# A decoder block on one core: the loop's score maxima split into two bf16 parts on GpSimd instead of VectorE

**Trace summary.** The page is one execution under the profiler, slowest core; times in us unless marked ns, Lnnn a source line. Parts: engine busy times, 40 slices in busy tenths (PEclk is TensorE's granted clock), DMA queues, the critical chain, the costliest instruction groups (busy, mean ns, idle before and its releaser), DMA issues.

```text
span 198.3 us, 5130 instructions
## 1 busy us (share of the span) xinstructions
PE 182.0 (92%) x1844; PEld 148.3 (75%) x1844; DVE 145.9 (74%) x426; ACT 107.8 (54%) x232; POOL 91.2 (46%) x144
## 2 busy tenths in 40 slices
PE   5899868989988998997999889999999999999993
PEld 2467536878876886885777668888888888888883
DVE  7599668689987887999899686976547555555554
ACT  8666575677767777675666776332263322232220
POOL 7344653654212224666767757294333333344200
PEclk9999999999999999999999999999999999999999
DMA  4825877665357765766764580000000001000001
GB/s 101 245 61 134 184 189 163 137 139 117 90 120 164 165 142 111 157 122 131 162 169 143 149 267 4 0 3 0 2 3 0 0 1 55 0 0 0 0 3 53
DMA packets 32850, 18.27 MB, mean 92 GB/s; under 512 B 22754, under 2 KB 31146, under 8 KB 32826
## 3 DMA queue, kind: packets, MB, share of 16 engines
q1 hardware_dynamic: 32682, 17.88, 38.3%
q10 hardware_dynamic: 144, 0.07, 0.1%
HBM read 11.35 MB, written 5.77 MB: 86 GB/s over the span
## 4 chain that ended last, share of the span: by engine, by line
PE 47%; DMA 27%; DVE 11%; SPq 7%; issue 4%; ACT 1%; POOL 1%; DVEq 0%; ACTq 0%; POOLq 0%
DMA scratch<-parts_x 13%; DMA scratch<-parts 10%; PE bank_t L515 6%; PE bank_r L515 6%; SPq L312 6%; DMA k_rows<-scratch 4%; PE bank_a L501 4%; PE bank_b L501 4%; PE bank_b L503 4%; PE bank_a L503 4%; PE bank_a L502 4%; PE bank_b L502 4%; PE bank_r L471 2%; DVE xn L827 2%; PE bank_a L433 2%
## 5 line engine op out<-in xcount | busy, mean ns | idle before, releaser
L835 DVE TENSOR_REDUCE neg_max<-bank_a 128x4 f32<-128x512 f32 x64 | 43.4, 685 | 9.7 <-PE bank_a L433 5.0
L767 ACT ACTIVATE probs<-bank_b 128x512 f32<-128x512 f32 x64 | 38.0, 594 | 9.7 <-PE bank_b L450 9.5
L433 PE MATMUL bank_a<-k_rows,q_rows 96*128 96x128 bf16 x256 | 24.7, 220 | 4.9 <-DMA k_rows<-scratch 4.2
L711 ACT ACTIVATE silu_sb<-bank_a 128x512 f32<-128x512 f32 x16 | 9.6, 598 | 33.7 <-PE bank_a L503 33.7
L1164 POOL TENSOR_SCALAR_AFFINE_SELECT probs<-probs 128x512 f32<-128x512 f32 x32 | 20.3, 638 | 11.2 <-ACT probs L767 11.1
L433 PEld LDWEIGHTS bank_a<-k_rows,q_rows 96*128 96x128 bf16 x256 | 17.0, 99 | 10.6 <-DMA k_rows<-scratch 6.8
L450 PE MATMUL bank_b<-q_rows,k_rows 96*128 96x128 bf16 x256 | 24.7, 219 | 0.2 <-DMA q_rows<-shift 0.2
L450 PEld LDWEIGHTS bank_b<-q_rows,k_rows 96*128 96x128 bf16 x256 | 18.3, 98 | 4.9 <-DMA q_rows<-shift 1.0
L1130 POOL TENSOR_SCALAR w_hi<-w_sb 128x512 fp32r<-128x512 f32 x14 | 8.6, 617 | 28.8 <-PE bank_b L503 28.6
L950 DVE TENSOR_TENSOR hid<-bank_a,silu_sb 128x512 f32<-128x512 f32 x16 | 11.0, 689 | 10.6 <-ACT silu_sb L711 10.5
L950 DVE TENSOR_TENSOR hid<-bank_b,silu_sb 128x512 f32<-128x512 f32 x16 | 11.1, 691 | 10.5 <-ACT silu_sb L711 10.5
(11 more groups left out here) (155 smaller groups left out, 414.6 us busy)
## 6 DMA issues: line engine op xcount, KB each, us to landing
q_rows<-scratch SPq DMA_DIRECT2D x16, 192.0 KB, 3.8
k_rows<-scratch SPq DMA_DIRECT2D x16, 192.0 KB, 4.3
w_sb<-in_L_ffn_w_dram SPq DMA_DIRECT2D x12, 256.0 KB, 3.4
scratch<-parts SPq DMA_DIRECT2D x8, 320.0 KB, 4.0
scratch<-parts_x SPq DMA_DIRECT2D x8, 320.0 KB, 4.5
q_rows<-fresh_rows SPq DMA_DIRECT2D x8, 72.0 KB
ctx_sb<-in_ctx_dram SPq DMA_DIRECT2D x1, 512.0 KB, 4.4
res<-in_x_dram SPq DMA_DIRECT2D x1, 256.0 KB, 3.4
```

Source lines behind the costliest of these rows:

```text
L433: mm = pe.matmul(bank[:, j * P:(j + 1) * P], q_rows[:, b, h, :], k_rows[:, b, h, :], start=(n < NB or j == 0), stop=(n < NB), skip_group_c ...
L711: act.activation(silu_sb[:, c, :], up_banks[c][0][:, :], ACT.Silu).then_inc(silu_done, 1)
L767: act.activation(probs[:, u % PR, :], bank_b[u % 2][:, :], ACT.Exp, scale=SCALE)\
L835: dve.tensor_reduce(neg_max[:, n % 2, g * GH:(g + 1) * GH], bank_a[u % 2][:, :].rearrange("p (h k) -> p h k", h=GH), AX.X, ALU.max, negate ...
```

**Old kernel.**

- median of 3 runs: 199.41 us (198.5 to 199.49)
- profiled execution: 199.99 us, its span 198.3 us
- busy in the span: PE 92%, DVE 74%, ACT 54%, POOL 46%
- chain that ended last: PE 47%, DMA 27%, DVE 11%, SPq 7%, issue 4%, ACT 1%, POOL 1%
- busy from 40 to 60 us: PE 18.39, DVE 17.85, ACT 14.82, POOL 7.56 us of 20
- busy from 80 to 100 us: PE 18.73, DVE 17.92, ACT 13.48, POOL 13.01 us of 20
- granted TensorE clock: 1.00 throughout

**Reference program.**

```python
x = x + attn(layernorm(x), w_qkv, w_proj, b_proj)          # rope on q and k, softmax
x = x + xattn(layernorm(x), ctx, ctx, mask, Wq, Wk, Wv, Wo)  # causal, padding mask, softmax
x = x + ffn(layernorm(x), w_gate, w1, w3, w2)
# ffn: logits = x @ w_gate; the two largest, softmax over them
#      h = silu(x @ w1[e]) * (x @ w3[e]); y[e] = h @ w2[e]; sum of the two chosen
```

**Patch.** The 14 splits of the loop (rounds 2 to 15) move from VectorE to GpSimd, as the same two instructions with the same operands. GpSimd does them in group 3 of a step, behind the masking of that group's unit and ahead of `sum_self` and `rest_self`. The splits of rounds 0 and 1, ahead of the loop, stay on VectorE.

```diff
+        nmh_hi_done = sem("nmh_hi_done")
@@ VectorE: split_max, used for rounds 0 and 1
             def split_max(n):
                 dve.wait_ge(max_done, NU * (n + 1))
-                if n >= 2:
-                    dve.wait_ge(nmT_ready, n - 1)
                 then(dve.tensor_copy(neg_max_h[:, n % 2, 0, :], neg_max[:, n % 2, :]))
@@ VectorE: the loop
                     if 0 <= u + LEAD_UNITS < UNITS:
                         maximum(u + LEAD_UNITS)
-                    if g == 3 and 0 <= n + 2 < NA:
-                        split_max(n + 2)
@@ GpSimd
+            def split_max(n):
+                pool.wait_ge(max_done, NU * (n + 1))
+                pool.wait_ge(nmT_ready, n - 1)
+                pool.tensor_copy(neg_max_h[:, n % 2, 0, :], neg_max[:, n % 2, :]).then_inc(nmh_hi_done, 1)
+                pool.wait_ge(nmh_hi_done, n - 1)
+                pool.tensor_tensor(neg_max_h[:, n % 2, 1, :], neg_max[:, n % 2, :], neg_max_h[:, n % 2, 0, :],
+                                   ALU.subtract).then_inc(nmh_done, 1)
@@ GpSimd: the loop
+                    if g == 3 and n + 2 < NA:
+                        split_max(n + 2)
                     if g == 3 and n + LEAD_PREP < NB:
                         sum_self(n + LEAD_PREP)
                         rest_self(n + LEAD_PREP)
```

**Outcome.** About level: a run takes 0.48% more time than it did.

| | before | changed |
|---|---|---|
| median | 199.41 us (197.42 to 199.93, 15 runs) | 199.96 us (199.38 to 202.67, 15 runs) |
| ratio to before | | 1.0048, 95% interval 1.0025 to 1.0070 |
| profiled execution, its span | 199.99 us, 198.3 us | 199.93 us, 198.1 us |
| busy | DVE 145.9, POOL 91.2 us | DVE 139.7, POOL 96.6 us |

The changed kernel is slower by 0.5%, about 0.95 us by the ratio; the two medians lie 0.55 us apart. A ratio leaves out executions over 1.5% above the fastest of their kernel, while the medians count all of them. The two profiled executions end alike only because the one of before (199.99 us) was slower than any of its 15 measured ones. So what follows compares stages, not spans.

The account below looks back on a forecast made before the run. The prediction took the DMA round trip to bound the loop up to 92.7 us, then TensorE for four steps. 4 x 0.1 = 0.4 us gained at most gave 199.41 - 0.4 = 199.0 us, range 198.0 to 200.6.

Parts of the forecast that it names:

- GpSimd has room in the self-attention steps, and the sums behind the splits are wanted only a step later: Self-attention steps, GpSimd: claimed room for the splits, with the sums behind them wanted a step later; no separate size given.
- The DMA round trip sets the pace of the first ten steps, so nothing in them is seen: First ten steps, up to 92.7 us: one DRAM store-and-load round trip per step sets the pace; nothing of VectorE's saving shows.
- the relief of VectorE: VectorE's step: two instructions with gaps, about 0.4 us, leave it 14 times, near 6 us in all.
- A gain of 0.1 us in each of the last four steps: Last four steps: the maximum starts some 0.35 us earlier, removing 0.1 us of chain wait each, 0.4 us at most.
- The GpSimd pair takes 0.52 us and keeps a slack of 0.1 us: Behind the masking ending at 104.50: two splits end near 105.05, about 0.1 us before TensorE loads the maxima at 105.19.
- The strongest way to slower: Six masked steps: GpSimd pair takes 1.05 us, misses the transpose by 0.4 us each, holding back TensorE; 201.4 us.
- The time, 199.0 us: Whole kernel: 199.41 - 0.4 = 199.0 us, no change beyond 0.5%.
- the range: Whole kernel: the forecast time was expected between 198.0 and 200.6 us.

**Why the prediction was wrong.**

**The main cause.** In the loop's first two steps the split stands on GpSimd ahead of the sum of the self parts and waits there for VectorE's last maximum. The sum starts 1.04 us later, and ScalarE's copy of it, which stands ahead of an exponential, later still (1.98 us idle instead of 0.93). TensorE then waits for the exponential, and the statistic behind the self parts on GpSimd is late too: the transposes of the maxima in step 2 and step 3 lie 7.00 us apart instead of 6.08. With these two splits moved behind the sum and all 14 still on GpSimd, the kernel measured 0.9986 of the kernel before (0.9961 to 1.0012); with them ahead of it, 1.0048 (1.0025 to 1.0070). With these two alone on GpSimd it measured 1.0036 (0.9999 to 1.0074), with the later twelve alone 0.9952 (0.9922 to 0.9983).

Point by point:

1. *GpSimd has room in the self-attention steps, and the sums behind the splits are wanted only a step later.* This is the step that failed. GpSimd did have room: 1.70 us idle ahead of the split. But that room was a wait, and the split's own wait, for VectorE's last maximum, ended later than the sum's. The sum was wanted at once, by a copy that stands ahead of an exponential on ScalarE. The trace of before showed it: ScalarE waited 1.5 us for the sum in these two steps; with the change it waited 3.6 us.

2. *The DMA round trip sets the pace of the first ten steps, so nothing in them is seen.* The first half is right for the kernel before. The second fails: the slack beside the round trip is smaller than the lateness. In the changed kernel's trace the chain runs through GpSimd, VectorE, TensorE and ScalarE from 43 us and comes back to the stores only at 58.7 us. And the relief of VectorE is seen a little: the step behind the late one (transposes of the maxima in step 3 and step 4) took 5.32 or 5.33 us in the five traces in which GpSimd does the later splits, and 5.51 to 5.60 us in the three in which VectorE does them. With the first two splits left on VectorE and twelve moved, the kernel took 198.12 us against 198.98 (0.9952, 0.9922 to 0.9983), which is more than this; the rest is not explained. Its chain still runs through the stores, so their times matter: the store that took 5.25 us in the trace of before (from 46.90) took 3.46 us in this one (from 47.63).

3. *A gain of 0.1 us in each of the last four steps.* It wasn't there. The last three transposes of the maxima start at 100.00, 105.30 and 110.60 us in both traces. The 0.16 us ahead of the weight loads at 105.45 was read as a wait for VectorE's maximum; with the maximum earlier the gap of 0.16 us is still there, so the maximum was not what it waited for. VectorE goes on earlier and then waits 0.51 us for TensorE.

4. *The GpSimd pair takes 0.52 us and keeps a slack of 0.1 us.* Right in the main. It took 0.50 us (104.44 to 104.94), and TensorE loaded at 105.19 as before, a slack of 0.25 us. The next masking slipped by 0.19 us (104.70 to 104.89), not 0.5. The strongest way to slower was sought here, in the masked steps, where nothing was lost.

5. *The time, 199.0 us.* 199.96 us was measured, by the ratio 0.5% slower than before, not 0.2% faster. It lies within the range, but the sign is wrong.

**How lateness becomes time.** It isn't in proportion. With the splits left on VectorE and only the wait for the maximum put ahead of the sum on GpSimd, ScalarE waited 2.7 us for the sums instead of 1.5 and no loss was measured (0.9974, 0.9944 to 1.0003). At 3.6 us about 0.95 us is lost. Two parts of it can be seen, best in the second measurement of the changed kernel (12 executions, beside 23 of the kernel before). In executions with a mean granted clock of 0.998 or more it took 199.37 us against 198.77. And in 6 of its 12 executions, against 4 of the 23, the mean clock was 0.991 or less; in the first measurement it was 5 of 15. One such trace shows TensorE busy for 1.42 of 2.90 us and then 3.5 us at a granted clock of 0.51, which stretches the step from 7.00 to 8.25 us. The five executions at 0.991 took 200.57 us in the median; in the first measurement the four at 0.991 took 200.32 against 199.88 of the others at 0.998 or more. With TensorE's idle time filled by matmuls that nobody reads, none of 12 had a clock below 0.998, and the median fell from 199.92 to 199.19 us; the ratio, 1.0041 (1.0007 to 1.0075), did not fall beyond its interval. So the fall of the clock follows from TensorE's idle time in that stretch and costs in those executions, but its share of the mean loss stays open.

The Trainium skill (TensorE: Matmul & The Clock Gate, "What's actually happening") says that the throttled level is the default and that activity releases it, with 1.2 and 2.4 GHz as the two levels. The trace agrees as to the levels: the 0.51 lies at the lower one, and the same group of four matmuls took 0.63 us there and 0.39 us at 1.00.

The same page (the table at its head) says that ScalarE works off its queue strictly in order. The trace agrees: the exponential starts at 43.53 us, behind the late copy that began at 43.00 and as that one is about to end (43.63).

**What to carry to other kernels.**

When work moves to an engine with idle time, ask of each place what the engine waits for there and who waits for what comes next. A new instruction that waits for a later event than its follower did delays the follower by the difference plus its own time, however idle the engine is. Put it in the gap behind the urgent one: here the two splits, 0.45 to 0.50 us each time, fit into GpSimd's wait for ScalarE, and the kernel measured 0.9986 of the kernel before. And don't take a chain through DMAs as room to be late elsewhere: here a lateness of about 1 us in a step of 6 us moved the chain from the stores to the engines for almost 16 us.

**What was not expected of the hardware.**

- A thin stretch of TensorE of about 3 us (busy 1.42 of 2.90 us) in the middle of dense work was followed by 3.5 us at a granted clock of 0.51 in one profiled execution and by none in another, of the same kernel. The mean granted clock of the first one is 0.991, a number that is easy to pass over; it goes with 1.2 us in one set of executions (200.57 against 199.37) and with 0.4 us in another (200.32 against 199.88).
- With six added matmuls of no use, which write 64 output rows, half of what the causal mask's matmul of 512 columns writes, the mean clock was 0.998 or more in 12 of 12 executions; without them it was in 6 of 12.
